# Spreading query and key rows by DMA through scratch memory in place of selection products

### What does this kernel compute?

```python
Q = proj(Wq, bq); K = proj(Wk, bk); V = proj(Wv, bv)        # (B, heads, L, 8)
K_sample = K[:, :, sample_idx, :]
QK_s = jnp.einsum('bhld,bhsd->bhls', Q, K_sample) * scale
M = QK_s.max(axis=-1) - QK_s.mean(axis=-1)
_, top_idx = jax.lax.top_k(M, U)                            # 25 of 64 queries per head
Q_red = jnp.take_along_axis(Q, top_idx[..., None], axis=2)
scores = jnp.einsum('bhud,bhld->bhul', Q_red, K) * scale
out_red = jnp.einsum('bhul,bhld->bhud', jax.nn.softmax(scores, axis=-1), V)
out = V.mean(axis=2) for every query, out_red where the query was chosen
x = layernorm(x + out @ Wo + bo)
```

### Which lines change?

The selection products, their matrices `rep` and the twelve items "A sq.", "A sk.." are gone. The columns of the query and key weights are reordered on the host. SyncE stores the high and low parts to scratch memory in HBM (three stores for queries, the high part twice, and two for keys) and then loads each tile back with eight transfers of 16 rows for the queries and eight for the keys. The value means are one product of 8 rows, stored to scratch memory and loaded back repeated over 64 rows. The sampled means column is no longer projected as a key (`SW` columns for `KW`). The scores wait for the spread rows. SyncE's list of a step begins with these transfers; weight pieces, inputs and stores of the step follow.

```diff
 SLOTS = [
     ["A xT", "F mT", "A xS"],
     ["A q", "A k0"],
-    ["A v", "A k1"],
-    ["A sq0", "A sq1", "F sel"],
-    ["A sq2", "A sq3", "A sk00", "A sk01"],
-    ["F aT", "A sk10", "F y", "A sk11"],
-    ["A sk20", "A sk21", "A sk30"],
-    ["A vm", "A sk31", "F x1T"],
+    ["A k1", "A v"],
+    ["F sel", "A vm"],
+    [],
+    ["F aT", "F y"],
+    [],
+    ["F x1T"],
 ]
...
+            def spread_queries_and_keys(c):
+
+                m, par = c + 1, (c + 1) % 2
+                wait(sp, q_spread, 128 * m)
+                wait(sp, k_spread, 128 * m)
+
+                def store_part(rows, parts, number):
+                    sp.dma_start(rows[par, :, number].rearrange("j r n -> r j n"), parts[:].rearrange("p b l -> p (b l)")).then_inc(parts_stored, 16)
+
+                def spread_parts(tile, rows, first, done):
+                    for copy in range(2):
+                        for j in range(4):
+                            row = 32 * j + 2 * HD * copy
+                            block = rows[par, j, first[copy]:first[copy] + 2]
+                            sp.dma_start(tile[row:row + 2 * HD, par].rearrange("p t b l -> p (t b l)"),
+                                         block.rearrange("a (d t) n -> (a d) (t n)", t=4)).then_inc(done, 16)
+
+                sp.wait_ge(hi_made, 3 * m + 1)
+                store_part(k.q_parts, qhi, 0)
+                store_part(k.q_parts, qhi, 2)
+                b, n = spare_bank(c, "A q")
+                sp.wait_ge(emptied[b], n)
+                store_part(k.q_parts, qlo, 1)
+                wait(sp, scored, UNITS * c)
+                sp.wait_ge(parts_stored, 80 * m + 48)
+                spread_parts(QS, k.q_parts, (0, 1), q_spread)
+                sp.wait_ge(hi_made, 3 * m + 3)
+                store_part(k.k_parts, khi, 0)
+                for name in ("A k0", "A k1"):
+                    b, n = spare_bank(c, name)
+                    sp.wait_ge(emptied[b], n)
+                store_part(k.k_parts, klo, 1)
+                sp.wait_ge(parts_stored, 80 * m + 80)
+                spread_parts(KS, k.k_parts, (0, 0), k_spread)
+                b, n = spare_bank(c, "A vm")
+                sp.wait_ge(emptied[b], n)
+                sp.dma_start(k.vm_rows[par], vmean[:]).then_inc(vm_stored, 16)
+                if c >= 1:
+                    b, n = spare_bank(c, "F aT")
+                    sp.wait_ge(filled[b], n)
+                sp.wait_ge(vm_stored, 16 * m + 16)
+                wait(sp, vm_spread, 32 * m)
+                for b2 in range(2):
+                    src = k.vm_rows[par].rearrange("(t b) d -> b t d", b=2)
+                    sp.dma_start(att[L * b2:L * b2 + L, par], src[b2].partition_broadcast(L)).then_inc(vm_spread, 16)
+
             load(0, 0)
             load(1, 1)
             for c in range(-1, NCH + 1):
+                if c + 1 < NCH:
+                    spread_queries_and_keys(c)
                 if 0 <= c + 1 < len(pieces):
                     stage_weights(c + 1)
...
                     elif name == "A vm":
-                        for n in range(BC):
-                            mean = xT[:, n, KW - 1:KW].to_broadcast([P, L])
-                            last = pe.matmul(bank[L * (n % 2):L * (n % 2) + L, P * (n // 2):P * (n // 2) + P],
-                                             mean, Wv[:], start=True, stop=True)
-                    elif name[:4] == "A sq":
-                        t = int(name[4])
-                        kept("A q")
-                        pe.matmul(bank[:], rep[:, 0, t], qhi[:].rearrange("p b l -> p (b l)"), start=True, stop=False)
-                        last = pe.matmul(bank[:], rep[:, 1, t], qlo[:].rearrange("p b l -> p (b l)"),
-                                         start=False, stop=True)
-                    elif name[:4] == "A sk":
-                        t, h = int(name[4]), int(name[5])
-                        kept("A k1")
-                        pe.matmul(bank[:, 0:4 * SW], rep[:, 2, t], khi[:, 4 * h:4 * h + 4, 0:SW],
-                                  start=True, stop=False)
-                        last = pe.matmul(bank[:, 0:4 * SW], rep[:, 3, t], klo[:, 4 * h:4 * h + 4, 0:SW],
-                                         start=False, stop=True)
+                        last = pe.matmul(bank[0:BC, 0:D], xT[:, :, KW - 1], Wv[:], start=True, stop=True)
...
                     if u == 0:
 
-                        if isinstance(c, int) and c == 0:
-                            for name in ("A sk30", "A sk31"):
-                                b, n = spare_bank(-1, name)
-                                pe.wait_ge(emptied[b], n)
-                        else:
-                            pe.wait_ge(probs, UNITS * c)
+                        pe.wait_ge(q_spread, 128 * (c + 1))
+                        pe.wait_ge(k_spread, 128 * (c + 1))
...
                     elif name == "A vm":
 
-                        act.copy(att[:, nxt], bank[:].rearrange("p (t d) -> p t d", t=TC)).then_inc(emptied[b], 1)
-                    elif name[:4] == "A sq":
-                        act.copy(QS[:, nxt, int(name[4])], bank[:].rearrange("p (b l) -> p b l", l=L)
-                                 ).then_inc(emptied[b], 1)
-                    elif name[:4] == "A sk":
-                        t, h = int(name[4]), int(name[5])
-                        act.copy(KS[:, nxt, t, 4 * h:4 * h + 4], bank[:, 0:4 * SW].rearrange("p (b s) -> p b s", s=SW)
-                                 ).then_inc(emptied[b], 1)
+                        wait(act, vm_stored, 16 * (c + 1))
+                        act.copy(vmean[:], bank[0:BC, 0:D]).then_inc(emptied[b], 1)
...
                     own.settle()
+                    dve.wait_ge(vm_spread, 32 * c)
                     mask = selT[:].bitcast(U32).rearrange("p (h a) -> p h a", a=1).to_broadcast([P, TC * H, HD])
...
+    k.q_parts = nc.dram_tensor("q_parts", (2, 4, 3, 4 * HD, BC * L), F16, kind="Internal").ap()
+    k.k_parts = nc.dram_tensor("k_parts", (2, 4, 2, 4 * HD, BC * SW), F16, kind="Internal").ap()
+    k.vm_rows = nc.dram_tensor("vm_rows", (2, BC, D), F32, kind="Internal").ap()
...
+    for name in ("L0_attn_Wq", "L0_attn_Wk", "L0_attn_bq", "L0_attn_bk"):
+        heads = v[name].reshape(-1, 4, 4, HD).transpose(0, 3, 2, 1)
+        v[name] = heads.reshape(v[name].shape)
```

More of the change, by code:

```diff
@@ L150, in attention @@
         selbd = sb("selbd", [P, 2, SELW])
-        rep = sb("rep", [P, 4, 4, P], F16)
         xin = sb("xin", [P, 2, TC, D])
@@ L155, in attention @@
         qhi, qlo = sb("qhi", [P, BC, L], F16), sb("qlo", [P, BC, L], F16)
-        khi, klo = sb("khi", [P, BC, KW], F16), sb("klo", [P, BC, KW], F16)
+        khi, klo = sb("khi", [P, BC, SW], F16), sb("klo", [P, BC, SW], F16)
         QS = sb("QS", [P, 2, 4, BC, L], F16)
@@ L160, in attention @@
         att = sb("att", [P, 2, TC, D])
+        vmean = sb("vmean", [BC, D])
         nmax, smax = sb("nmax", [P, 2, 8]), sb("smax", [P, 2, 8])
@@ L198, in attention @@
         hi_made = sem("high_parts_made")
+        parts_stored = sem("query_and_key_parts_stored")
+        q_spread, k_spread = sem("query_rows_spread"), sem("key_rows_spread")
+        vm_stored, vm_spread = sem("value_means_stored"), sem("value_means_spread")
         scored = sem("scores_filled")
@@ L264, in _ @@
             pool.wait_ge(consts, 2)
-            pool.memset(rep[:], 0.0).then_inc(consts, 1)
             pool.memset(selbd[:], 0.0).then_inc(consts, 1)
@@ L268, in _ @@
             pool.memset(top0[:], BIG).then_inc(consts, 1)
-            pool.wait_ge(consts, 6)
+            pool.wait_ge(consts, 5)
             for half in range(2):
                 pool.memset(VB[L * half:L * half + L, :, :, :, (HD + 1) * half + HD], 1.0).then_inc(consts, 1)
[L273 to L279, removed]
+                pool.wait_ge(consts, 6 + half)
             def body(c, par, scores, prepare, finish):
@@ L320, in _ @@
                       ).then_inc(bias_through, 1)
-            pe.wait_ge(consts, 24)
+            pe.wait_ge(consts, 7)
             pe.wait_ge(folded, FOLDED)
@@ L351, in item @@
                         h = int(name[-1])
-                        last = pe.matmul(bank[:, 0:4 * KW], Wk[:],
-                                         xT[:, 4 * h:4 * h + 4, :].rearrange("p b s -> p (b s)"),
+                        last = pe.matmul(bank[:, 0:4 * SW], Wk[:], xT[:, 4 * h:4 * h + 4, 0:SW],
                                          start=True, stop=True)
@@ L482, in item @@
                     elif name == "A q":
+                        wait(act, parts_stored, 80 * (c + 1))
                         act.activation(qhi[:], bank[:].rearrange("p (b l) -> p b l", l=L), ACT.Identity,
@@ L486, in item @@
                         h = int(name[-1])
-                        act.activation(khi[:, 4 * h:4 * h + 4], bank[:, 0:4 * KW].rearrange("p (b s) -> p b s", s=KW),
```

(5 more changed lines are left out.)

### What does the profiler show before the change?

One profiled execution on the slowest core, in us unless ns is written; L12 is line 12 of the kernel. 1 busy time (PEld: TensorE's weight loads), 2 busy tenths in 40 slices (PEclk: granted clock), 3 DMA queues, 4 the chain that ended last, 5 costly groups with the idle time before them and its releaser, 6 DMA issues. The chain is left out here.

```text
span 1373.3 us, 27534 instructions
## 1 busy us (share of the span) xinstructions
PE 1222.1 (89%) x9842; PEld 884.9 (64%) x9842; DVE 1041.9 (76%) x2754; ACT 785.0 (57%) x1506; POOL 457.2 (33%) x442
## 2 busy tenths in 40 slices
PE   4888888888888883999999999999849999999996
PEld 2656656666666662777677777767637777777774
DVE  1787777777777774688888888888727788778885
ACT  3777767777777741455454545555425555655554
POOL 3011111121111111566566665666522222222222
PEclk9999999999999965999999999999969999999999
DMA  1000000001000001433343333323100110110111
GB/s 48 18 25 25 25 25 25 23 25 42 23 23 23 15 18 45 139 93 105 105 124 93 88 122 119 98 86 104 52 23 8 24 31 24 23 28 22 29 24 24
DMA packets 66745, 69.19 MB, mean 50 GB/s; under 512 B 22704, under 2 KB 40880, under 8 KB 66608
## 3 DMA queue, kind: packets, MB, share of 16 engines
q1 hardware_dynamic: 66608, 67.42, 16.9%
HBM read 54.55 MB, written 12.85 MB: 49 GB/s over the span
## 5 line engine op out<-in xcount | busy, mean ns | idle before, releaser
L847 POOL TENSOR_TENSOR hl<-hg,hh 128x512 fp32r<-128x512 f32 x176 | 235.5, 1350 | 182.9 <-ACT hh L950 182.4
L950 ACT CAST hh<-hg 128x512 fp32r<-128x512 f32 x256 | 158.4, 619 | 192.2 <-DVE hg L1019 190.5
L1019 DVE SCALAR_TENSOR_TENSOR hg<-psH,gs 128x512 f32<-128x512 f32 x256 | 173.7, 684 | 52.7 <-PE psH L912 47.8
L1310 ACT ACTIVATE sg<-psgate 128x512 f32<-128x512 f32 x144 | 85.8, 596 | 152.3 <-PE psup L1264 152.3
L1355 DVE TENSOR_TENSOR tu<-sg,psup 128x512 f32<-128x512 f32 x128 | 87.7, 685 | 72.3 <-ACT sg L1310 72.3
L427 PE MATMUL psP<-ident,PR 128*128 128x128 f32 x512 | 93.1, 309 | 42.6 <-ACT PR L525 42.6
L1242 POOL TENSOR_TENSOR hl<-hg,hh 128x512 fp32r<-128x512 f32 x48 | 62.2, 1296 | 200.4 <-ACT hh L1317 200.4
L285 POOL TENSOR_TENSOR rstd<-vare,minus_half 128x4 f32<-128x4 f32 x16 | 16.3, 1018 | 305.7 <-DVE vare L666 305.7
L441 PEld LDWEIGHTS psO<-VB,PT 128*64 128x64 f32 x2048 | 77.3, 142 | 58.7 <-ACT PT L519 29.8
L519 ACT COPY PT<-psP 128x512 f32<-128x512 f32 x128 | 74.7, 584 | 63.8 <-PE psP L427 63.8
L910 PE MATMUL psH<-XTh,Winh 128*128 128x512 f32 x256 | 110.0, 430 | 0.0
(11 more groups left out here) (203 smaller groups left out, 3029.3 us busy)
## 6 DMA issues: line engine op xcount, KB each, us to landing
gs<-gate_rows SPq DMA_DIRECT2D x128, 256.0 KB, 4.0
xr<-x_rows SPq DMA_DIRECT2D x32, 256.0 KB, 2.6
xin<-in_x SPq DMA_DIRECT2D x32, 128.0 KB, 2.8
x_rows<-x1s SPq DMA_DIRECT2D x16, 256.0 KB, 2.8
x_rows<-x2s SPq DMA_DIRECT2D x16, 256.0 KB, 4.5
out<-x3s SPq DMA_DIRECT2D x32, 128.0 KB, 2.5
wts<-in_ctx SPq DMA_DIRECT2D x32, 64.0 KB, 3.9
ids<-in_itok_BxS2xS SPq DMA_DIRECT2D x32, 64.0 KB, 3.4
```

What stands on the lines that cost most here:

```text
L847: pool.tensor_tensor(hl[:, u % 4], hg[:, u % 4], hh[:, u % 4].bitcast(F32), ALU.subtract).then_inc(lo_made["gpsimd"], 1)
L950: act.copy(hh[:, u % 4], hg[:, u % 4]).then_inc(hi_made, 1)
L1019: stt(hg[:, u % 4], psH[g % HELD][:], 0.0, gs[:, u // 2], ALU.max, ALU.mult).then_inc(gated, 1)
```

### How long did it take before?

| what | value |
|---|---|
| time, median of 3 runs | 1375.0 us (1374.15 to 1376.01) |
| profiled execution: its own time | 1375.07 us |
| profiled execution: its span | 1373.3 us |
| TensorE matmul, weight load: busy | 1222.1 us, 884.9 us |
| VectorE, ScalarE, GpSimd: busy | 1041.9, 785.0, 457.2 us |
| granted TensorE clock, mean of the span | 0.949 |
| bytes moved by DMA | 69.19 MB, mean 50 GB/s |

### What happened to the run time?

Change in run time: +5.2%.

The changed kernel takes 1447.4 us (1443.81 to 1448.38, 4 runs) against 1375.4 us: the ratio is 1.052, with a 95% interval of 1.050 to 1.054. It is slower, by 72 us, though TensorE has fewer products to make. The profiled execution has a span of 1444.9 us.

The account below looks back on a forecast made before the run. The prediction took VectorE's 24.3 us per attention step as the floor, 26.5 us with waits at high clock. Expecting a mixed clock and 29.3 us, it took 14 x 1.4 = 20 us off, giving 1355 us, range 1312 to 1405 us.

Parts of the forecast that it names:

- What bounds the step: Attention step: TensorE and VectorE feed each other in turn; VectorE's 24.3 us of work becomes the floor of a step.
- the prediction's rule: Attention step: any work queued on TensorE between its exchanges with VectorE lengthens the step; no size given.
- The work removed: Selection products per attention step: 5.4 us of TensorE for keys, an estimated 3.5 us for queries, plus wide value-mean products.
- The step that failed: Granted clock in a full attention step: high in the first units, half in later ones, about 29.3 us a step.
- The price of a step at half clock: Full attention step wholly at half clock: 29.1 us plus some 4 us for remaining projections, 33 us.
- that anchor: Last scoring step, already without selection products: 29.1 us at a granted clock of 0.50, taken as the base for half clock.
- the worst case named: Clock at half for whole attention steps: 14 steps of 33 us, about 1408 us; chance of slower 0.35.
- The transfers: Some 26 added transfers per attention step, expected hidden except for a few us ahead of the first scores.
- The start: Ahead of the first scores: a few us of the added transfers expected not to be hidden.
- A step of 26.5 us at full clock: Attention step if the clock stays high: 26.5 us with remaining waits, a gain of 59 us over 14 steps.

### Why was the prediction wrong?

The main cause: with the selection products gone, TensorE is granted half its clock for most of the attention (0.66 in the mean of 100 to 460 us, 0.94 before), and at half clock the products left in the chain with VectorE and ScalarE take up to 1.85 times as long (the query projection 1.92 us for 1.04 us). A step of the attention goes from 30.7 to 35.2 us, over 13 steps 58.8 of the 72 us lost. Two runs show it from both sides. Cutting the selection products of the kernel before to 16 columns each, so that it scores rows that are no queries or keys, with nothing else changed, gave a clock of 0.69, steps of 34.1 us and 1423.7 us. Giving the changed kernel 45 products per step whose results nobody reads, mostly in places where TensorE waited, gave a clock of 1.00, steps of 29.8 us and 1373.5 us.

The Trainium skill, page "TensorE: Matmul & The Clock Gate", section "What's actually happening", says that the half clock is the default state and that activity lifts it. These two runs agree with that, 0.69 with less work and 1.00 with more. The agreement is in direction: how much of a step would be lost here is known from the rows alone.

Point by point:

- What bounds the step was right in the main. TensorE and VectorE hand the work of a unit to each other through ScalarE, and no engine was full: at a clock of 0.66 VectorE was busy 27.71 of 40 us though it kept all its work, so it waited, mainly for TensorE's products. But the prediction's rule that any work queued on TensorE between them lengthens the step did not hold as stated: with 45 products added, most of them in waits, the step fell from 35.2 to 29.8 us.
- The work removed was sized too large, though the forecast times do not use it: 5.4 us for the keys, as the sum of the lengths of single products, and an estimated 3.5 us for the queries. The products overlap. In the kernel before, four products of the keys, each shown 0.33 us long, start at 263.97, 264.14, 264.32 and 264.49 us, so each takes some 0.17 us of the engine, and a query product, by its starts, some 0.215 us. With 16 and 8 of them in a step that is an estimated 4.5 us in place of 8.9 us. And it is the work that kept the clock up, so counting it as a gain was the error in sign: nearly all of it taken away without any other edit made the steps 3.4 us longer.
- The step that failed is the clock, which was foreseen and mis-sized. The prediction had the clock high in the first units of a step, whose projections are dense, and half behind them, for 29.3 us a step. In the trace it was the other way round. In the step read closely the first 10 us ran at 0.50 with TensorE shown busy 9.60 us of them; the clock rose only behind the query projection and half of the key projection, stayed up for 8 us (0.92), and fell to 0.50 for the last 17 us. Every other step from 101 to 558 us began at half clock as well, for 8 to 15 us. So the dense part paid the half clock itself: the query projection took 1.92 us for 1.04 us, the sample product 1.99 us for 1.11 us.
- The price of a step at half clock was too low as well. The last scoring step, which prepares nothing, took 29.1 us before and after, so that anchor held. The prediction added 4 us for the projections left in a full step; the full step took 35.2 us, 6.1 us more than that anchor, although 10.5 us of it in the mean ran at full clock. Even the worst case named, 33 us a step and 1408 us in all, lay under the result, and the range ended at 1405 us.
- The transfers (24 a step by the code, not some 26) were hidden in the steps, as forecast. Without the spreading transfers and their stores from the third chunk on, so that later chunks were scored with the rows of the first two, the steps took 35.0 us instead of 35.2 us in one run.
- The start was mis-sized too. A few us were forecast ahead of the first scores; they began 5.5 us later, because stores, query rows and key rows follow each other, TensorE stood idle for 14.8 us, and the granted clock of the first 60 us was 0.77 where it had been 1.00. By the mixing of the heads in the second step 12.3 us were lost.
- A step of 26.5 us at full clock was not reached in any run. With the clock at 1.00 the steps took 29.8 us, with 45 idle products in them, under 1 us less than the 30.7 us of the kernel before, and that run lost 11.8 us at the start as well. What the removal would be worth with the clock held up for nothing is still open.

One result stays unexplained. 32 idle products ahead of the weighings took the changed kernel from 1447.4 to 1424.8 us at a clock of 0.84; the same products without the spreading transfers gave 0.72 and 1474.5 us in one run. How much clock a given work brings back depends on how it falls in time, and that was not separated.

### What carries over to other kernels?

Before work is taken off TensorE, look at the granted clock in a stretch of the kernel that already lacks that work, and price all that remains at that clock, the dense parts included: here they ran at half clock before it rose. Where an engine in a chain loses work and the time grows, test it from both sides: remove the work alone, and put idle work of the same engine into its waits. Idle work helps most where the engine waits anyway: 45 products, mostly in waits, gave 1373.5 us, and 64 products, mostly in the path, gave 1430.1 us at nearly the same clock (1.00 and 0.95).

### What did the runs show of the hardware?

- The busy share of a profile hides the clock: at a granted clock of 0.66 TensorE was shown busy 34.15 of 40 us with 436 matmuls, before, at 0.96, 35.08 of 40 us with 522.
- The clock was lost without any long idle stretch. In the step read above, the waits ahead of TensorE's products between 205 and 240 us are 1.3 us at the longest. The Trainium skill, page "TensorE: Matmul & The Clock Gate", section "A second HAM failure mode: psum-queue depth-cycling", tells of a kernel whose short idle times between groups of products were enough to make the clock swing; this trace agrees, with 0.50, 0.92 and 0.50 within one step. The kernel before had short waits and a fall in each step too, and there the clock was back within 5 us.
- The length shown of a product is not what it takes from TensorE: four products in a row were each shown 0.33 us long and started 0.17 us apart.
- Issuing is not free: one of SyncE's spreading transfers took 420 ns of its queue in the median, so a set of eight took 3.5 to 4.7 us to issue in the step read above, about as long as a transfer of the keys takes to land (4.0 us in the median). In the steps this was hidden. At the start it was not: there the eight of the queries took 3.59 us and the eight of the keys 3.55 us to issue, one after the other, while TensorE waited.
